# A two-layer recurrent loop reordered, with the output gates' scaling moved from VectorE to ScalarE

## The diff under test

Half A and the encoder now share instructions (AZ), and half B is alone (BB). On PE the parts of the step come in another order, the encoder's matmuls go ahead of the last ones of A, and the input columns of four steps are multiplied at once (from_inputs, four columns wide) after every fourth step, instead of one column in each step. POOL's copy of an input column is gone. The split of the encoder state uses a mask (z_low) and full columns of 128 partitions instead of three instructions on 20 partitions. scale_o leaves DVE: ACT does it with a Copy activation that has a scale and a bias. The loop makes 632 steps, 8 in a turn, instead of 630, 6 in a turn. Setting up the weights gets one more copy.

```diff
-UL = 6
-STEPS = 630
+UL = 8
+BL = 4
+STEPS = 632
...
         def _(pe):
+            def from_inputs(par, at, steps):
+                z = z_in[:, at:at + BL]
+                for gate in range(3):
+                    pe.matmul(ps_a[:, par, gate * BL:(gate + 1) * BL], w_in[:, 3 * gate, :], z, ...)
+                    pe.matmul(ps_a[:, par, ZAT + gate * BL:ZAT + (gate + 1) * BL], w_xe[:, gate, :], steps, ...)
+                    pe.matmul(ps_b[:, par, gate * BL:(gate + 1) * BL], w_in[:, 3 * gate + 1, :], z, ...)
+                pe.matmul(ps_oa[:, par, 0:BL], w_in[:, 9, :], z, ...)
+                pe.matmul(ps_oa[:, par, ZAT:ZAT + BL], w_xe[:, 3, :], steps, ...)
+                pe.matmul(ps_ob[:, par, 0:BL], w_in[:, 10, :], z, ...)
...
                     pe.wait_ge(a_hi, t + u + 1)
+                    by_hi(b, 1, 0)
+                    by_hi(a, 0, 0)
                     pe.wait_ge(b_hi, t + u + 1)
+                    by_hi(a, 0, 1)
                     pe.wait_ge(z_ready, t + u + 1)
+                    (4 matmuls of one column: encoder's recurrent part)
+                    pe.wait_ge(a_lo, t + u + 1)
+                    by_lo(a, 0, 0)
+                    pe.wait_ge(b_lo, t + u + 1)
+                    by_lo(a, 0, 1).then_inc(a_ready, 1)
+                    by_lo(b, 1, 1)
+                    by_lo(b, 1, 0)
+                    by_hi(b, 1, 1).then_inc(b_ready, 1)
                     for k in range(KF):
+                        by_hi(oa, 0, k, O)
+                        last = by_lo(oa, 0, k, O)
+                    last.then_inc(oa_ready, 1)
+                    for k in range(KF):
+                        by_hi(ob, 1, k, O)
+                        last = by_lo(ob, 1, k, O)
+                    last.then_inc(ob_ready, 1)
+                    if s == BL - 1:
+                        from_inputs(1 - par, u - BL + 1, mem.xe_parts[:, bass.ds(t + (u + 1), BL)])
...
         def _(act):
                     act.wait_ge(a_ready, n)
+                    act.activation(acted_a[:, 0:3, :], in_a, ACT.Tanh, scale=0.5 / G_SCALE).then_inc(a_acted, 1)
+                    act.wait_ge(b_ready, n)
+                    act.activation(acted_b[:, 0:3, 0], ..., ACT.Tanh, scale=0.5 / G_SCALE).then_inc(b_acted, 1)
                     act.wait_ge(oa_ready, n)
+                    act.activation(acted_oa[:], ..., ACT.Tanh, scale=0.5 / G_SCALE).then_inc(oa_acted, 1)
+                    act.wait_ge(h_kept, n)
+                    act.wait_ge(oa_acted, n)
+                    act.activation(o_scaled[:, u, AZ], acted_oa[:], ACT.Copy, scale=H_SCALE / 2, bias=H_SCALE / 2).then_inc(oa_scaled, 1)
                     act.wait_ge(a_cell, n)
+                    act.activation(tanh_c[:, u, AZ], acted_a[:, 3, :], ACT.Tanh, scale=0.5).then_inc(a_tanh_c, 1)
                     act.wait_ge(ob_ready, n)
+                    act.activation(acted_ob[:], ps_ob[:, par, s:s + 1], ACT.Tanh, scale=0.5 / G_SCALE).then_inc(ob_acted, 1)
+                    act.wait_ge(ob_acted, n)
+                    act.activation(o_scaled[:, u, BB], acted_ob[:], ACT.Copy, scale=H_SCALE / 2, bias=H_SCALE / 2).then_inc(ob_scaled, 1)
                     act.wait_ge(b_cell, n)
+                    act.activation(tanh_c[:, u, BB], acted_b[:, 3, :], ACT.Tanh, scale=0.5).then_inc(b_tanh_c, 1)
...
         def _(dve):
                     dve.wait_ge(a_acted, n)
+                    terms_of(terms_a, acted_a).then_inc(a_terms, 1)
                     dve.wait_ge(a_terms, n)
+                    cell_of(acted_a, terms_a).then_inc(a_cell, 1)
                     dve.wait_ge(b_acted, n)
+                    terms_of(terms_b, acted_b).then_inc(b_terms, 1)
+                    dve.wait_ge(b_terms, n)
+                    cell_of(acted_b, terms_b).then_inc(b_cell, 1)
+                    dve.wait_ge(oa_scaled, n)
                     dve.wait_ge(a_tanh_c, n)
+                    state(h_hi[:, even, 0:1], a).then_inc(a_hi, 1)
+                    dve.scalar_tensor_tensor(out=z_hi[:], in0=tanh_c[:, u, z:z + 1], scalar=o_scaled[:, u, z:z + 1],
+                                             in1=z_low[:], op0=ALU.mult, op1=ALU.mult).then_inc(z_split, 1)
                     dve.wait_ge(a_hi, n + 1)
+                    state_lo(h_lo[:, even, 0:1], a, h_hi[:, even, 0:1]).then_inc(a_lo, 1)
+                    dve.wait_ge(ob_scaled, n)
                     dve.wait_ge(b_tanh_c, n)
+                    state(h_hi[:, even, 1:2], b).then_inc(b_hi, 1)
+                    dve.wait_ge(z_split, n)
+                    state_lo(z_column, z, z_hi[:]).then_inc(z_ready, 1)
                     dve.wait_ge(b_hi, n + 1)
+                    state_lo(h_lo[:, even, 1:2], b, h_hi[:, even, 1:2]).then_inc(b_lo, 1)
```

More of the change, by code:

```diff
@@ L39 @@
 XE_MAX = 60000.0
-UL = 6
-STEPS = 630
[L42 to L47, removed]
+UL = 8
+BL = 4
+STEPS = 632
+LAG = 5
+ONES = (96, 97)
+XE_HI = list(range(52, 92))
+XE_LO = list(range(98, P)) + list(range(20, 30))
+C_ONE = 80.0
+SATURATE = 60.0
+APART = 8
 VECS = ['L0_gnn_b_gcn', 'L1_gnn_b1', 'L1_gnn_b2', 'L1_gnn_bn1_gamma', 'L1_gnn_bn1_beta', 'L1_gnn_bn1_mean',
@@ L533, in gcn_input @@
             hi, lo = ph.sb("hi", [P, N], F16), ph.sb("lo", [P, N], F16)
-            product_ready, bias_ready, xe_ready, hi_ready, lo_ready, parts_ready = (ph.sem(n) for n in (
-                "product_ready", "bias_ready", "xe_ready", "hi_ready", "lo_ready", "parts_ready"))
+            product_ready, bias_ready, xe_ready, hi_ready, lo_ready = (ph.sem(n) for n in (
+                "product_ready", "bias_ready", "xe_ready", "hi_ready", "lo_ready"))
             block = ph.block()
@@ L547, in _ @@
                 dve.tensor_tensor(b_enc[:, 0:1], b_enc[:, 0:1], b_enc[:, 1:2], ALU.add).then_inc(bias_ready, 1)
-                dve.memset(mem.xe_parts[:, N:], 0.0)
+                dve.memset(mem.xe_parts[:, N:], 0.0).then_inc(bias_ready, 1)
                 dve.wait_ge(product_ready, 1)
-                dve.wait_ge(bias_ready, 1)
+                dve.wait_ge(bias_ready, 2)
                 dve.tensor_scalar(xe[:], product[:, 0:N], b_enc[:, 0:1], XE_MAX, ALU.add, ALU.min).then_inc(xe_ready, 1)
@@ L561, in _, with lstm_weights @@
                 dve.scalar_tensor_tensor(out=mem.xe_parts[:, 0:N], in0=hi[:], scalar=rows[:, 3:4], in1=lo[:],
[L562 to L568, removed]
+                                         op0=ALU.mult, op1=ALU.add)
+def lstm_weights(nc, raw, rec_parts, in_parts, xe_weights):
     with Phase(nc, "weights") as g:
@@ L598, in _ @@
                                          scalar=rows[:, 0:1], in1=part2[:].rearrange("p g m -> p (g m)"),
-                                         op0=ALU.mult, op1=ALU.add)
+                                         op0=ALU.mult, op1=ALU.add).then_inc(lo_ready, 1)
+                dve.wait_ge(lo_ready, 3)
+                dve.tensor_copy(xe_weights[:], in_parts[:].rearrange("p (g b) m -> p g b m", b=3)[:, :, 2, :]).then_inc(hi_ready, 1)
+                dve.wait_ge(hi_ready, 3)
+                for gate in (1, 3):
+                    dve.memset(xe_weights[ONES[0]:ONES[0] + 1, gate, ONES[0]:ONES[1] + 1], SATURATE * W_SCALE)
 def lstms(nc, mem, raw):
     with Phase(nc, "lstm") as ph:
-        w_rec, w_in = ph.sb("w_rec", [P, KF, 2, 4 * F], F16), ph.sb("w_in", [P, 12, P], F16)
-        lstm_weights(nc, raw, w_rec, w_in)
-        inputs = ph.sb("inputs", [P, UL], F16)
+        w_rec, w_in, w_xe = ph.sb("w_rec", [P, KF, 2, 4 * F], F16), ph.sb("w_in", [P, 12, P], F16), ph.sb("w_xe", [P, 4, P], F16)
+        lstm_weights(nc, raw, w_rec, w_in, w_xe)
+        z_low = ph.sb("z_low", [P, 1])
+        z_in = ph.sb("z_in", [P, UL], F16)
+        z_hi = ph.sb("z_hi", [P, 1], F16)
         h_hi, h_lo = ph.sb("h_hi", [P, 2, KF], F16), ph.sb("h_lo", [P, 2, KF], F16)
-        acted = ph.sb("acted", [P, 4, 3])
-        terms = ph.sb("terms", [P, 2, 3])
-        acted_o = ph.sb("acted_o", [P, 3])
+        acted_a, acted_b = ph.sb("acted_a", [P, 4, 2]), ph.sb("acted_b", [P, 4, 1])
+        terms_a, terms_b = ph.sb("terms_a", [P, 2, 2]), ph.sb("terms_b", [P, 2, 1])
+        acted_oa, acted_ob = ph.sb("acted_oa", [P, 2]), ph.sb("acted_ob", [P, 1])
         o_scaled, tanh_c = ph.sb("o_scaled", [P, UL, 3]), ph.sb("tanh_c", [P, UL, 3])
-        z_rows = ph.sb("z_rows", [P, 1], F16)
         ps_a, ps_b = ph.ps("ps_a", [P, 2, 512]), ph.ps("ps_b", [P, 2, 512])
@@ L632, in lstms @@
         a_cell, b_cell, a_tanh_c, b_tanh_c = (ph.sem(n) for n in ("a_cell", "b_cell", "a_tanh_c", "b_tanh_c"))
-        a_hi, a_lo, b_hi, b_lo, z_hi, z_ready = (ph.sem(n) for n in ("a_hi", "a_lo", "b_hi", "b_lo", "z_hi", "z_ready"))
-        h_kept, xe_filled = ph.sem("h_kept"), ph.sem("xe_filled")
+        a_hi, a_lo, b_hi, b_lo, z_split, z_ready = (ph.sem(n) for n in ("a_hi", "a_lo", "b_hi", "b_lo", "z_split", "z_ready"))
+        h_kept = ph.sem("h_kept")
         block = ph.block()
-        HALF_A, HALF_B = slice(0, 1), slice(1, 3)
+        ZAT = 64
+        AZ, BB = slice(0, 2), slice(2, 3)
```

(116 more changed lines are left out.)

27 lines of the change are left out of this document (1 added, 26 removed).

## What the kernel has to compute

```python
def lstm_unbatched(x, Wih, Whh, bih, bhh):
    xW = x @ Wih.T + (bih + bhh)
    def step(carry, xt):
        h, c = carry
        gates = xt + h @ Whh.T
        i, f, g, o = jnp.split(gates, 4)
        c = jax.nn.sigmoid(f) * c + jax.nn.sigmoid(i) * jnp.tanh(g)
        h = jax.nn.sigmoid(o) * jnp.tanh(c)
        return ((h, c), h)
    ...
agg = jax.ops.segment_sum(x[src], dst, num_segments=N_NODES)
h = jax.nn.relu(agg @ W_gcn.T + b_gcn)
z = lstm_unbatched(h, Wih_e, Whh_e, bih_e, bhh_e)
out = lstm_unbatched(z, Wih_d, Whh_d, bih_d, bhh_d)
```

## The kernel as it stood

| | before |
|---|---|
| time, median of 3 runs | 3646.33 us (3637.27 to 3647.91) |
| span of the profiled execution | 3629.9 us |
| PE busy, whole span | 3028.7 us, 83% |
| DVE busy, whole span | 2269.9 us, 63% |
| ACT busy, whole span | 1144.2 us, 32% |
| POOL busy, whole span | 1123.0 us, 31% |
| matmuls of one step (code) | 60 |

### Profiler output for the unedited kernel

How to read it: one execution, slowest core, us unless ns; L and a number is a source line. 1 busy time by engine, 2 the same in 40 slices (tenths; PEclk the granted TensorE clock), 3 DMA queues, 4 the chain that set the end, 5 groups by cost and what they waited for, 6 DMA issues and landing times. The chain is left out here.

```text
span 3629.9 us, 131097 instructions
## 1 busy us (share of the span) xinstructions
PE 3028.7 (83%) x47192; PEld 2167.4 (60%) x47192; DVE 2269.9 (63%) x11458; ACT 1144.2 (32%) x5301; POOL 1123.0 (31%) x2034
## 2 busy tenths in 40 slices
PE   8799688888888888888857589548997988997985
PEld 6555688888888888888833234224554644554652
DVE  4476777777777777777745354324565564655662
ACT  0133343344433444334412134200112650112651
POOL 0264111111111111111147000005883535883540
PEclk9899555555555555555569755777777986777997
DMA  0243000000000000000035000002331213331210
GB/s 10 86 106 83 1 0 0 0 0 0 0 0 0 0 0 0 0 0 0 0 89 161 21 1 0 12 23 79 92 91 39 61 47 100 91 91 39 60 43 8
DMA packets 121109, 130.08 MB, mean 36 GB/s; under 512 B 74403, under 2 KB 93015, under 8 KB 120551
## 3 DMA queue, kind: packets, MB, share of 16 engines
q0 software_dynamic: 87040, 87.83, 9.3%
q1 hardware_dynamic: 31714, 37.24, 3.8%
q10 hardware_dynamic: 2306, 4.41, 0.3%
HBM read 124.83 MB, written 3.84 MB: 35 GB/s over the span
## 5 line engine op out<-in xcount | busy, mean ns | idle before, releaser
L657 PE MATMUL lstm_ps_a<-lstm_h_hi,lstm_w_rec 128*128 128x1 f16 x7560 | 402.1, 169 | 126.3 <-DVE lstm_h_hi L751 119.0
L798 POOL TENSOR_TENSOR l_h_all<-lstm_o_scaled,lstm_tanh_c 128x2 f32 x630 | 124.1, 197 | 1131.6 <-DVE lstm_h_hi L751 1131.6
L657 PEld LDWEIGHTS lstm_ps_a<-lstm_h_hi,lstm_w_rec 128*128 128x128 f16 x7560 | 298.9, 106 | 191.4 <-DVE lstm_h_hi L751 177.9
L657 PE MATMUL lstm_ps_b<-lstm_h_hi,lstm_w_rec 128*128 128x1 f16 x7560 | 376.0, 165 | 0.0
L740 DVE SCALAR_TENSOR_TENSOR lstm_terms<-lstm_acted 128x2 f32<-128x2 f32 x1260 | 206.5, 164 | 198.0 <-ACT lstm_acted L708 159.1
L664 PE MATMUL lstm_ps_a<-lstm_h_lo,lstm_w_rec 128*128 128x1 f16 x3780 | 289.8, 169 | 32.5
L708 ACT ACTIVATE lstm_acted<-lstm_ps_a 128x3 f32<-128x3 f32 x630 | 109.6, 174 | 639.1 <-PE lstm_ps_a L664 639.1
L755 DVE SCALAR_TENSOR_TENSOR lstm_h_lo<-lstm_tanh_c,lstm_o_scaled,lstm_h_hi 128x1 f16<-128x1 f32 x1260 | 286.3, 227 | 20.6 <-issue 0.2
L657 PEld LDWEIGHTS lstm_ps_b<-lstm_h_hi,lstm_w_rec 128*128 128x128 f16 x7560 | 299.0, 104 | 0.0
L1681 POOL DMA_INDIRECT mess_rows<-table,mess_index x170 | 214.9, 1264 | 232.6 <-DVE mess_index L1769 215.4
L664 PE MATMUL lstm_ps_b<-lstm_h_lo,lstm_w_rec 128*128 128x1 f16 x3780 | 275.4, 165 | 0.0
(11 more groups left out here) (366 smaller groups left out, 8629.4 us busy)
## 6 DMA issues: line engine op xcount, KB each, us to landing
gin_attr<-edge_attr SPq DMA_DIRECT2D x85, 125.0 KB
sums_dst_row<-dst_row SPq DMA_DIRECT2D x17, 312.5 KB
sums_prev_row<-prev_row SPq DMA_DIRECT2D x17, 312.5 KB
scores_attr<-small_attr_t SPq DMA_DIRECT2D x170, 15.6 KB, 2.7
scores_left<-table,scores_index POOLq DMA_INDIRECT x170, 4.2
scores_right<-table_r,scores_index POOLq DMA_INDIRECT x170, 4.1
mess_rows<-table,mess_index POOLq DMA_INDIRECT x170, 4.2
sums_rows<-x_table,sums_index POOLq DMA_INDIRECT x85
```

What stands on the lines that cost most here:

```text
L657: ins = pe.matmul(column, w_rec[:, k, part, m:m + P], h_hi[:, before, k:k + 1], start=False, stop=False, skip_group_check=True)
L798: pool.tensor_tensor(mem.h_all[:, :, bass.ds(t + u, 1)].rearrange("p k one -> p (k one)"), o_scaled[:, u, 0:2], tanh_c[:, u, 0:2], ALU.mul ...
```

## Measured

The edit cost 1.6% of the run time.

The changed kernel takes 3699.36 us (median of 4 runs, 3690.51 to 3708.85) against 3643.98 us (median of 4, 3637.27 to 3647.91): 55.4 us more, ratio 1.0155, 95% interval 1.0132 to 1.0178.

A forecast was written before the change was run, and what follows sets the result against it. A chain through PE, ACT and DVE was taken to bound the loop: 1.45 us to h_hi of B plus a 0.86 us tail, 2.31 us a step, 1460 us for 632 steps, 24 us more; leaning back, 3665 us, range 3590 to 3725.

The forecast's parts named there:

- the sign: Whole kernel: forecast slower, 3665 us, with chances 0.33 faster, 0.15 same, 0.52 slower.
- The chain, not busy time, sets the step: Loop: a chain through PE, ACT and DVE sets the time, 2.28 us a step before the change.
- The tail from the state of half B to the next step: End of a step, from h_hi of B to the next tanh of A: about 0.86 us instead of 0.95.
- The order of events on ScalarE: ACT, after tanh of A: tanh oa 0.48, Copy 0.68, tanh cell A 0.79, tanh ob 0.90, Copy 1.10, tanh cell B 1.21.
- The state of half B at 1.45 us: Loop step: h_hi of B comes 1.45 us after the first tanh of A, against 1.33 before.
- the sum: Loop step: 1.45 + 0.86 = 2.31 us; 632 steps make 1460 us, 24 us more.
- The spacings on ScalarE: ACT: independent instructions start 0.11 us apart; a Copy waiting for its own tanh comes about 0.2 us later.
- The two Copies cost more than DVE is spared: ACT in the loop: two Copies waiting inside ACT cost more than DVE is spared, since DVE has idle time there.
- Leaning back from the sum: Whole kernel: forecast set a little back from 24 us more, as DVE spacings are uncertain by 0.1 us a step.
- The way to the other side: Loop: ACT starts closer than 0.11 us, DVE fully pipelines the encoder's split; step 2.17 us, kernel about 3580; faster 0.33.

## Review

### Why the prediction had the sign and missed the size

The changed kernel is slower by 55.4 us because the scaling of the output gates on ScalarE (ACT in the profile) and a bad order of waits make the state of half B, the second 128 of the decoder's 256 units, 0.20 us later on the chain that closes a step, while the rest of the change shortens the tail behind that state by only 0.10 us. About 0.13 of the 0.20 us is the order of the waits: with nothing changed but the two waits swapped ahead of three instructions the changed kernel takes 3621.55 us instead of 3699.36, 77.8 us less, and is faster than the kernel before. The other 0.06 us comes from the line on ScalarE, where a Copy (the instruction that scales) waits for its own tanh ahead of a tanh that is ready: with both Copies moved further back instead, the kernel takes 3575.61 us, 45.9 us less than with the waits swapped. With the scaling alone put back on VectorE (DVE) the changed kernel takes 3556.66 us: the remaining parts of the change gain 80.8 us on the kernel before (3637.45 us beside that run), and the scaling on ScalarE, with its waits as they are, costs 142.7 us on top, so the loss outweighs the gain.

Point by point, in the time after the first tanh of half A (which the encoder now shares):

- **The chain, not busy time, sets the step: right.** ScalarE is busy 244.64 of 500 us in the loop and VectorE 297.48, yet the step went from 2.280 to 2.373 us.
- **The tail from the state of half B to the next step, forecast 0.86 us instead of 0.95: right, 0.85.** The low part of that state follows it by 0.21 us (forecast 0.20 to 0.26) instead of 0.38. The forecast put this down to three small encoder instructions between the two; the trace has one there, on 20 partitions, and the other two behind the low part. Before, that one started 0.03 us after the full one ahead of it had ended (1003.21 + 0.16 = 1003.37, and the row below). Now the instruction in its place, on all 128 partitions, starts 0.08 us after the start of the one ahead (1002.84 to 1002.92). The Trainium skill, page VectorE: DVE Perf Modes, section Two Vector instructions with no wait between them, gives as a model that an instruction whose partitions start in another group of 32 than the last ones is held until all earlier ones have ended; the trace agrees, since those 20 rows start at partition 32. From the trace of the kernel before:

```profile
1003.40 0.15 DVE L751 TENSOR_TENSOR lstm_z_rows<-lstm_o_scaled,lstm_tanh_c 20x1 f16<-20x1 f32 x1
```

- **The order of events on ScalarE: right.** Tanh of B at 0.32, of the output gate of A at 0.48, then Copy, tanh of cell A, tanh of the output gate of B, Copy, tanh of cell B, one behind the other.
- **The state of half B at 1.45 us: wrong, it is 1.53. This is the step that failed.** The forecast let the first Copy start about 0.2 us after the start of the tanh that it waits for, at 0.68, and it starts at 0.75; it put the state 0.24 us behind the start of the last tanh, and it comes 0.29 behind. Both instructions have two waits, and the late one is named last, which the diff shows and the sum left out. With the waits swapped, the gap ahead of the Copy falls from 0.09 to 0.03 us, that ahead of the state from 0.10 to 0.03, in all 632 steps; the state stands at 1.39 and the step at 2.24 us.
- **The spacings on ScalarE were a little too long, the other way.** The forecast used 0.11 us between starts and 0.20 for a Copy behind its own tanh; the trace has 0.09 (tanh of cell A to tanh of the output gate of B) and 0.18. The 0.11 came from two rows of which the second waited for something else: the tanh of cell A, at 1002.47, for its cell, which VectorE ended at 1002.44. With the waits swapped the state of B came at 1.39, not 1.45: so one error of the sum hid a part of the other.
- **"The two Copies cost more than DVE is spared": true as far as it goes, but not the reason for the sign.** Even with the waits in the good order the Copies leave the kernel at 3621.55 us, 64.9 us above the one with the scaling on VectorE. But that is ratio 0.9957 (0.9943 to 0.9972) to the kernel before: the shorter tail pays for them. The forecast was 19 us of loss, the measurement 55.4. The sign came out because of a cost that the sum did not hold, which was luck.
- **Leaning back from the sum, as VectorE's spacings were uncertain: not borne out.** It took about 5 us off the 24 that the sum gave, and the tail, where those spacings lie, came out as summed.
- **The way to the other side, 2.17 us a step with closer spacing on ScalarE and the encoder's split fully pipelined on VectorE: both of its conditions came about in part** (0.09 us behind the tanh of cell A, but 0.11 behind a Copy; 0.08 and 0.13 us between starts on VectorE), and the step did not get there, for the first Copy waits in line ahead of the tanh of cell A. With both Copies moved behind that tanh and that of the output gate of B, still on ScalarE, and the Copy's other wait moved to the head of the step, the step takes 2.158 us and the kernel 3575.61 us.

The savings do not add up, as each lies on the same chain: with the Copies gone or later, the state of half B no longer starts when its waits end but 0.13 us behind the low part of half A's state on VectorE, at 1.30 and 1.33 us. With the scaling on VectorE the state of half A, at the head of that line, still names its late wait last and starts 0.10 us after its tanh; what the other order would give there was not tried.

In the two profiled executions the loop differs by 63 us (1435 to 1498 us between the first and the last state). From the last state to the end, in layers that the change does not touch, they took 1806 and 1822 us. In the traces of the four further kernels that stretch took 1811 to 1825 us (1820 in the kernel before with its waits swapped), so it varies by up to some 20 us between executions and does not follow the change; why was not looked into.

### What to carry to other kernels

In a loop whose step is one chain through several engines, moving work to the idler engine is no gain in itself: here ScalarE had more idle time than VectorE, and in no place that was tried did the scaling cost less there than on VectorE (3575.61 us at best against 3556.66). Where it stands matters more: place an instruction that waits for its own predecessor behind whatever could run meanwhile. Where an instruction has two waits, look which of them sits on the instruction and which stands ahead of it, and let the one on the instruction be the one that ends last. Compare every gap between a producer's end and its consumer's start in the trace: here gaps of 0.03 and of 0.10 us beside each other showed where a wait stood badly.

### What the runs showed of the hardware that I had not expected

- A wait that stands as an instruction of its own ahead costs 0.06 us on ScalarE and 0.07 us on VectorE when it is the one that ends late (gaps of 0.09 and 0.10 us instead of 0.03, in every step). In the kernel before, swapping two pairs of waits and nothing else took it from 3637.45 to 3728.06 us.
- Instructions on ScalarE overlap by more than I took from the rows: one starts 0.05 us after the start of a tanh of 128x1 from PSUM (1001.88 to 1001.93 in the run with the Copies later), 0.09 after a tanh of the cell, 0.11 after a Copy. The Trainium skill, page ScalarE: Activation LUTs, section What ACT_TABLE_LOAD costs, has back-to-back activations overlap by about 93 ns; the trace has 0.09 for the Copy of 0.20 us and its successor 0.11 later, and 0.10 for the tanh of 0.15 us and its successor.
- VectorE's three-operand instruction with a scalar from memory lasts 0.21 to 0.22 us, and the next one starts 0.13 us after its start at the soonest in the rows of a step. This became the limit as soon as ScalarE was no longer it: in the runs with the Copies gone or later, the state of half B starts 0.13 us behind such an instruction.
